# Other rounds for the operand splits, and one V product moved ahead of the last PV product, in a pipelined attention stage

## The edit

The next group's first V product is listed in round 19, the last, and no longer at the head of the burst. In round 19 the PV product of the last two units stands behind the general products, so the V product is now ahead of it on TensorE, and ScalarE's copy of its result is ahead of the high part of the attention output. The splits of chunk 1 go from round 12 to 11, of chunk 4 from 15 to 17, and of chunk 5 from 16 to 17 (low parts one round later each: 12, 18 and 18). All this is in the three groups that have a next one.

```diff
     if not last:
         for n, part in enumerate((0, 2, 1, 3)):
             rounds[14 + n].append(("qk", 1, part))
-        after = [("v", 1, n) for n in range(2 * GT)] + after
+        rounds[19].append(("v", 1, 0))
+        after = [("v", 1, n) for n in range(1, 2 * GT)] + after
     return rounds, after
...
-SPLIT_ROUNDS = (11, 12, 13, 14, 15, 16)
+SPLIT_ROUNDS = (11, 11, 13, 14, 17, 17)
```

## The program it belongs to

```python
x = x + 0.5 * ffn(layernorm(x))
x = x + attn(layernorm(x))
x = x + 0.5 * ffn(layernorm(x))

# attn: 2048 tokens, blocks of 128, 16 heads of 64
q, k, v = split(conv1d(x, conv_w) + conv_b, 3)       # 256 channels each
qh, kh, vh = q @ wq + bq, k @ wk + bk, v @ wv + bv    # 16 heads x 64
p = softmax(causal(qh * scale @ kh.T))                # in blocks of 128
o = (p @ vh) @ wo + bo
return o @ proj_w + proj_b
```

## Where the time went without the edit

| | us |
|---|---|
| median of three runs | 1063.77 |
| lowest and highest | 1061.96, 1066.59 |
| profiled execution, its own time | 1063.77 |
| its span | 1062.0 |
| TensorE busy (PE) | 928.4 (87%) |
| VectorE busy (DVE) | 715.6 (67%) |
| ScalarE busy (ACT) | 453.2 (43%) |
| GpSimd busy (POOL) | 370.4 (35%) |
| mean granted TensorE clock | 0.962 of full |

### One profiled run, no edit

The page is one execution under the profiler, slowest core; times in us unless marked ns, Lnnn a source line. Parts: engine busy times, 40 slices in busy tenths (PEclk is TensorE's granted clock), DMA queues, the critical chain, the costliest instruction groups (busy, mean ns, idle before and its releaser), DMA issues.

```text
span 1062.0 us, 15599 instructions
## 1 busy us (share of the span) xinstructions
PE 928.4 (87%) x4960; PEld 701.2 (66%) x4960; DVE 715.6 (67%) x1469; ACT 453.2 (43%) x1127; POOL 370.4 (35%) x307
## 2 busy tenths in 40 slices
PE   3898889886999899897987997899798888999997
PEld 2576667663334687686766886778577666688786
DVE  5677775567898888455487288368729946766652
ACT  3434444342134236144565356345625554334331
POOL 2145555564443210000121233214213441455555
PEclk8799999997999999998997999999999999999999
DMA  9333322321324341753002022211141264343233
GB/s 298 129 120 119 119 79 79 139 80 70 117 91 149 119 149 50 286 205 148 26 2 93 7 81 70 70 39 59 59 130 61 96 254 169 116 160 139 94 129 114
DMA packets 41469, 119.88 MB, mean 113 GB/s; under 512 B 5696, under 2 KB 14912, under 8 KB 40000
## 3 DMA queue, kind: packets, MB, share of 16 engines
q1 hardware_dynamic: 41408, 119.11, 32.3%
HBM read 87.64 MB, written 31.46 MB: 112 GB/s over the span
## 4 chain that ended last, share of the span: by engine, by line
PE 48%; DVE 15%; issue 5%; ACT 4%; DMA 2%; SPq 0%; POOL 0%; DVEq 0%; POOLq 0%; ACTq 0%
PE a_p_g L1762 16%; PE a_p_g L624 11%; PE c_p_m L1219 5%; PE c_p_m L1221 3%; PE c_p_m L1223 3%; PE c_p_m L1222 3%; PE a_p_s L1786 2%; ACT a_s L1559 2%; DVE a_sums L1663 2%; DVE a_s L1660 2%; PE a_p_o L1810 1%; DVE a_pt L1677 1%; DMA c_raw<-in_conv_w_dram 1%; DVE c_xs_lo L1625 1%; PE a_p_s L567 1%
## 5 line engine op out<-in xcount | busy, mean ns | idle before, releaser
L1492 POOL TENSOR_TENSOR a_s<-a_s,a_sums 128x512 f32<-128x512 f32 x64 | 66.6, 1040 | 309.1 <-DVE a_sums L1669 309.1
L276 POOL TENSOR_TENSOR f_y<-f_y,f_res 128x512 f32<-128x512 f32 x64 | 82.8, 1294 | 144.8 <-DVE f_y L478 144.5
L1559 ACT ACTIVATE a_s<-a_s,a_nmx 128x128 f32<-128x128 f32 x256 | 99.3, 390 | 44.5 <-DVE a_nmx L1665 44.5
L1762 PE MATMUL a_p_g<-c_xs_hi,x_room 128*128 128x512 f32 x256 | 97.7, 429 | 20.5 <-DVE c_xs_lo L1625 12.2
L624 PE MATMUL f_p_m<-f_wsign,f_a_hi 128*128 128x512 f32 x256 | 106.3, 415 | 0.0
L624 PE MATMUL f_p_m<-f_wsign,f_a_lo 128*128 128x512 f32 x256 | 102.6, 401 | 0.0
L624 PE MATMUL a_p_g<-f_wsign,f_a_hi 128*128 128x512 f32 x256 | 102.5, 400 | 0.0
L624 PE MATMUL a_p_g<-f_wsign,f_a_lo 128*128 128x512 f32 x256 | 100.4, 392 | 0.0
L1219 PE MATMUL c_p_m<-c_vf,c_ring_f 128*128 128x512 f32 x192 | 87.0, 610 | 9.3 <-DVE c_ring_f L896 6.2
L1221 PE MATMUL c_p_m<-c_vh,c_ring 128*128 128x512 f32 x192 | 76.3, 397 | 9.9 <-DVE c_ring L1102 8.1
L273 POOL TENSOR_TENSOR f_res<-f_res,f_hbias 128x512 f32<-128x512 f32 x64 | 83.2, 1300 | 0.0
(11 more groups left out here) (218 smaller groups left out, 2240.3 us busy)
## 6 DMA issues: line engine op xcount, KB each, us to landing
c_raw<-in_conv_w_dram SPq DMA_DIRECT2D x24, 768.0 KB, 4.3
f_w_raw<-in_w_t_dram SPq DMA_DIRECT2D x8, 1024.0 KB, 11.0
f_res<-in_x_dram SPq DMA_DIRECT2D x16, 512.0 KB, 4.0
x_after_ffn<-f_y SPq DMA_DIRECT2D x8, 1024.0 KB, 6.1
f_xin<-x_after_attention SPq DMA_DIRECT2D x8, 1024.0 KB, 7.2
f_res<-x_after_attention SPq DMA_DIRECT2D x16, 512.0 KB, 3.9
out_dram<-f_y SPq DMA_DIRECT2D x8, 1024.0 KB, 6.1
f_xin<-in_x_dram SPq DMA_DIRECT2D x7, 1024.0 KB, 8.2
```

Of the source, the lines that this page charges most:

```text
L276: pool.tensor_tensor(y[:, p, t, h], y[:, p, t, h], res[:, t, h], ALU.add).then_inc(y_done, 1)
L1492: pool.tensor_tensor(s[:, r], s[:, r], sums[:, r].unsqueeze(2).broadcast_to([P, 4, P]), ALU.mult).then_inc(probs_ready, 1)
L1559: done = act.activation(s[:, r, h, :], s[:, r, h, :], ACT.Exp, bias=nmx[:, r, h:h + 1], scale=SCALE, accum_out=sums[:, r, h:h + 1])
L1762: mm = pe.matmul(p_g[:, bank, :], a, b, start=n == 0, stop=n == len(pairs) - 1)
```

## Timing with the edit

The kernel now needs 1.0% more time.

The changed kernel took 1074.95 us, the median of four runs (1073.34 to 1075.46), against 1062.87 us for the kernel before in the same comparison: a ratio of 1.0105, 95% interval 1.0077 to 1.0135. It is slower, and by more than the range of the prediction allowed. The ratios in this text are estimated from all runs of both kernels and not from the two medians, whose quotient is 1.0114 here.

The account below looks back on a forecast made before the run. VectorE was taken to pace the last nine rounds of the first three groups, TensorE not full. Later TensorE restarts of 0.7, 0.7 and 1.9 us made +3.3, taken as +2.5: 1066.3 us, range 1061.5 to 1070.

Parts of the forecast that it names:

- The hoisted V product: Burst start, first three groups: V product waits for the late second subtraction; TensorE restarts 0.7, 0.7, 1.9 us later, together +3.3.
- The closed wait in round 15: Round 15: without the 1.0 us cast, VectorE's 1.42 us wait for the output's high part mostly closes, without TensorE gaining.
- the chain behind: TensorE from its 2.46 us K-chunk wait to the last transposes: stays, so transposes end about 0.2 us later or level.
- The prediction's way to a faster kernel: Closed 1.42 us wait reaches TensorE in three groups, round 11's is absorbed: 3 x 1.4 back, about 1060.5 us; faster 0.07.
- The cast in round 11: Round 11, ahead of the output's high part: VectorE's 1.38 us wait grows about 1.0; about 0.4 late remains at K chunks.
- a short gap: After the subtraction leaves a later round: takes up some of round 11's 1.0 us delay, leaving about 0.4 us.
- the pacing engine: Last nine rounds of the first three groups: VectorE paces, nearly without gaps, apart from waits of 1.38 and 1.42 us.

## Review

### Why the prediction was wrong

The prediction was 1066.3 us, within half a per cent of before, with a range of 1061.5 to 1070; the kernel took 1074.95 us against 1062.87, a ratio of 1.0105.

**The main cause.** The change slows the ends of the first three attention groups in two ways. First, the last two low parts (VectorE's subtractions on chunks 4 and 5) now come behind the last copy of transposed probabilities, and the V product that needs them stands ahead of a PV product that was ready: TensorE waits 2.66 us where it waited 2.10 (second group) and 0.95 (third). With the late splits and the V product alone, chunk 1 left in its old round, the kernel took 1068.73 us against 1064.52, ratio 1.0030, and the part of the trace with the three groups was 4.3 us longer. Second, the cast of chunk 1 stands ahead of the high part of the attention output in ScalarE's list: with the cast put behind it, and nothing else different from the full change, the kernel took 1068.79 us, ratio 1.0047, and that part was 4.6 us shorter than in the full change. This second way costs only in company of the first: alone it left the time as it was (ratio 1.0003). In the traces the two ways make 4.3 and 4.9 of the 9.19 us; by the ratios (1.0030 without chunk 1's move, 1.0105 with it) the second has the larger share. TensorE's longer waits there (2.60 and 1.42 us instead of 1.58 and 0.49) were followed by matmuls at half clock. Of the 9.19 us by which the three groups grew, 5.56 us is matmuls that took longer.

**The hoisted V product: the wait was right, the sum met by luck.** The prediction held that the product would not fill the wait, but lengthen it, since its low part came after the last copy. It made the wait 2.8 us, which was to cost 0.7, 0.7 and 1.9 us in the three groups, 3.3 us. (Its terms 670.5 + 0.6 + 2.0 make 673.1 and not the 673.2 it writes.) The wait was 2.75, 2.66 and 2.66 us, which is 0.7, 0.6 and 1.7 us longer than before. The kernel with late splits and V product showed groups longer by 1.1, 0.5 and 2.65 us, 4.3 us, close to the forecast; but 2.45 us of that is TensorE busy for longer, which the prediction did not have, and in the second group +1.85 us ahead of the V product and -1.32 us in the burst nearly cancel. What the prediction did not see is that either half alone is a gain: the late splits alone gave a ratio of 0.9962, and the V product alone 0.9966, because with the splits in their old rounds it waits only 1.49 and 0.35 us in the second and third group. The loss is in the pair. Why the late splits alone gain is only partly known: in the second group two waits of 0.78 and 0.83 us stand for one of 2.10, but in the third the same two stand for 0.95.

**The closed wait in round 15: right that it gives nothing, wrong on the chain behind.** With the cast of chunk 4 gone from ahead of the output's high part, the prediction had VectorE's wait for that part close and TensorE get nothing of it. The wait fell from 1.42 to 0.26 us, and TensorE got nothing, as expected: its wait for the K chunks' low parts stayed at 2.48 us (2.46 before). But the prediction had TensorE end its last transposes level or 0.2 us later, counted from that wait. They ended 7.12 us behind it and not 5.82, so 1.3 us later, with a granted clock of 0.83 over that stretch instead of 1.00. The prediction's way to a faster kernel did not come, and its 1060.5 us was not what its terms give: 3 x 1.4 us against a loss of 3.3 is 1062.9, and the "and more" beside it has no size.

**The cast in round 11: the step that failed.** The prediction let VectorE's wait grow by 1.0 us (measured: 1.38 to 2.40) and then let a short gap take most of it up, so that 0.4 us would be left at the K chunks; its total of 3.3 us did not even hold that, and was cut to 2.5 without a row. Measured from the same point of the second group, the K product there started 2.43 us later (50.62 us against 48.19). The waits are not what is missing: the later copy went straight into TensorE's wait for it, +1.02 us, the second subtraction in round 12 delayed the mask of the next scores, +0.93 us, and the wait for the Q chunks' low parts, 2.00 us, went away, together -0.05 us. What is missing is the clock: the granted clock fell from 1.00 to 0.75 of full over 13.6 us, which is a part of it at 1.2 instead of 2.4 GHz; 16 score matmuls took 2.08 us instead of 1.16, and TensorE was busy 2.49 us longer in all. VectorE, which the prediction took for the pacing engine, in turn waited 1.98 us for the transposes that these products delayed. With the cast behind the output's high part the K product started only 0.40 us later than before.

**The clock was left out of the sum.** The prediction counted waits only and put the clock at nothing, without a reason. In the second group it measured 2.49 us in that stretch and 1.51 us in the next, less 1.34 us in the burst, where the kernel before had its lower clock and the changed one had not; together that is 2.64 of the 2.96 us by which this group grew. The Trainium skill, page "TensorE: Matmul & The Clock Gate", section "HAM oscillation — how this bites in real kernels", tells of a kernel whose short spells of matmuls are each followed by a wait for data, so that each next one starts at half rate and the price is paid every time. The trace agrees that the price comes again: in each of the three groups the 16 score matmuls took 2.08 us. But not every spell between waits pays it: before, the same place, between waits of 1.58, 0.49 and 2.00 us, was at full clock in the second group.

**What stays open.** Chunk 1's split moved alone left the time as it was (ratio 1.0003), though the copy's wait was as long (2.62 us) and the clock as low: there, a last wait of 2.10 us shrank to 0.95 and took the delay up. With the late splits the last wait cannot shrink so, as the V product's low part comes only after the last copy; this is argued from the order, and chunk 1 was not run with only one of the other two moves. Filling 2.2 us of the waits with repeated matmuls held the clock up in that stretch and made it 1.70 us shorter, but the burst had the lower clock instead, which took 1.53 us back, and the kernel took 1072.17 us (ratio 1.0077, 1.0054 to 1.0101; that of the change is 1.0077 to 1.0135). Putting the cast behind the output's high part was followed by the same lower clock in the burst of the second group, and most of its gain is in the other two. So the price of the lower clock in a stretch is shown; how much of the loss would be left if the clock never fell is not, and no run here shows what decides at which wait it falls.

### What to carry to other kernels

Two moves that each shorten a wait can lengthen it together: before a product is hoisted into a wait, look up when its last operand comes in the new order, and what ready work it then blocks behind it on an engine that runs in order. A cast of 1 us put ahead of a step that another engine waits for can cost more than 1 us when that wait passes on to TensorE, since the matmuls behind it may run at half clock, and nothing where a later wait takes the delay up; put it behind that step. Sum the busy time and the granted clock by stretch, not only the waits: here longer busy time was 5.56 of 9.19 us.

### What the runs showed of the hardware that was not expected

Equal waits need not give an equal clock. With the cast behind the output's high part, TensorE waited 1.59 and 1.43 us in the second group and 1.58 and 1.42 us in the third, yet the granted clock of the stretch behind was 0.86 in the one and 1.00 in the other:

```profile
653.93:666.54 12.61, 8.70 (x69) 6.99 (x69) 11.32 (x20) 8.64 (x31) 3.12 (x3) 0.86 0.33 106
...
749.06:760.91 11.85, 7.14 (x68) 5.73 (x68) 11.59 (x20) 8.73 (x31) 3.12 (x3) 1.00 0.34 111
```

The lower clock costs 1.56 us of busy time there (8.70 against 7.14) but only 0.76 us of the stretch, as a part of it falls into time that TensorE would have waited anyway: its next wait, for the K chunks' low parts, was 2.48 us in the one and 3.29 in the other.

The same is seen with the same program. The kernel with the V product alone moved runs as the kernel before does up to round 19, and in the second group it had the same three waits, 1.58, 0.48 and 2.00 us; yet the stretch behind the first of them had a clock of 0.87 and not 1.00, and took 12.83 us instead of 12.18:

```profile
648.47:661.30 12.83, 8.77 (x68) 6.94 (x68) 11.28 (x20) 9.91 (x32) 3.12 (x3) 0.87 0.32 104
```
